# Relative-position attention: the projection of the values in the loop's first four steps, in place of among the first raw scores

## The edit

The projection of pair p of batches no longer follows a raw group ahead of the loop; it stands in step p of the loop, behind the scores of the next step. Its additions on VectorE stand in the same step, behind the addition of positions and the inversion. The instructions and their data are the same.

```diff
-    VALUES_AFTER = range(HALF - 1, FIRST - 4, 4)
@@ TensorE
             for kind, number in early:
                 (place_queries, place_keys, raw)[kind](number)
-                if kind == RAW and number in VALUES_AFTER:
-                    project_values(VALUES_AFTER.index(number))
...
             for n in range(N + 4):
                 if n + 1 < N:
                     scores(n + 1)
+                if n < s.PAIRS:
+                    project_values(n)
                 if 2 <= n < N + 2:
                     turn_weights(n - 2)
@@ VectorE
                 if kind == RAW and number % 3 == 1:
                     copy_raw(number)
-                if kind == RAW and number in VALUES_AFTER:
-                    copy_v(VALUES_AFTER.index(number))
             for n in range(N + 5):
                 if n < N:
                     add_positions(n)
                 if 1 <= n < N + 1:
                     invert(n - 1)
-
+                if n < s.PAIRS:
+                    copy_v(n)
                 if n - 5 in COPIED_AFTER:
```

## The computation

```python
h = conv_over_time(x, W) + b                 # 64 batches, 252 steps, 128 channels, context 5
h = relu(batchnorm(h))                       # moments over all batches
x = layernorm(h)
q, k, v = x @ Wq + bq, x @ Wk + bk, x @ Wv + bv      # 8 heads of depth 16
p = pos_emb @ Wp + bp
bd = rel_shift((q + pos_bias_v) @ p.T)[..., :T] * scale
scores = (q + pos_bias_u) @ k.T * scale + bd
h = h + (softmax(scores) @ v) @ Wo + bo
h = h + ffn(layernorm(h))
```

## Where the time went without the edit

| what | value |
|---|---|
| time, median of 3 runs | 306.01 us (305.94 to 306.12) |
| time of the profiled execution | 303.61 us |
| its span, slowest core (all cores) | 301.8 us (296.2 to 301.8) |
| TensorE matmul busy | 271.3 us, 90% |
| VectorE busy | 216.8 us, 72% |
| ScalarE busy | 166.4 us, 55% |
| GpSimd busy | 106.2 us, 35% |
| mean granted clock of TensorE, by core | 0.938 to 0.958 |
| DMA, main queue | 50.14 MB, 56.1% of 16 engines' span |

### Profiler output for the unedited kernel

The page is one execution under the profiler, slowest core; times in us unless marked ns, Lnnn a source line. Parts: engine busy times, 40 slices in busy tenths (PEclk is TensorE's granted clock), DMA queues, the critical chain, the costliest instruction groups (busy, mean ns, idle before and its releaser), DMA issues.

```text
span 301.8 us, 5604 instructions; the slowest of 8 cores (296.2 to 301.8 us)
## 1 busy us (share of the span) xinstructions
PE 271.3 (90%) x1762; PEld 200.3 (66%) x1762; DVE 216.8 (72%) x599; ACT 166.4 (55%) x476; POOL 106.2 (35%) x129
## 2 busy tenths in 40 slices
PE   2999999999999999659698899999899998999980
PEld 2777978888888888534475566666566665666750
DVE  3669699999974003396728469979786879989864
ACT  2262740033030002359554899898989897957762
POOL 8300000004000000331190478547855594655510
PEclk9999999999999999987969579999999999999996
DMA  7980845151000000000479999999999999994013
GB/s 162 264 301 10 244 173 211 60 209 46 3 1 1 2 0 0 1 0 2 139 197 260 255 321 310 298 317 327 265 282 329 325 282 308 291 261 130 1 48 91
DMA packets 40949, 50.75 MB, mean 168 GB/s; under 512 B 2904, under 2 KB 38584, under 8 KB 39992
## 3 DMA queue, kind: packets, MB, share of 16 engines
q1 hardware_dynamic: 40396, 50.14, 56.1%
q10 hardware_dynamic: 524, 0.25, 0.4%
HBM read 28.35 MB, written 18.86 MB: 156 GB/s over the span
## 4 chain that ended last, share of the span: by engine, by line
PE 24%; DMA 8%; DVE 6%; ACT 5%; POOL 4%; issue 3%; SPq 0%; DVEq 0%; ACTq 0%; POOLq 0%
DMA bd<-scratch_scores 8%; PE e_p L1197 7%; PE o_p L1215 6%; PE s_p L1168 5%; ACT e_sb L1286 3%; POOL e_sb L1114 2%; PE raw_p L1152 2%; POOL q_rows L1099 1%; PE o_p L1184 1%; ACT raw_sb L1272 1%; DVE x_neg L1354 1%; PE raw_p L1134 1%; DVE q_stack L1417 1%; DVE y L1367 1%; PE raw_p L1237 1%
## 5 line engine op out<-in xcount | busy, mean ns | idle before, releaser
L1114 POOL TENSOR_TENSOR e_sb<-e_sb,inverse 128x504 f32<-128x504 f32 x64 | 65.7, 1031 | 51.6 <-DVE inverse L1343 51.5
L348 PE MATMUL gram_p<-x_parts 128*128 128x512 f32 (+1 forms) x312 | 77.7, 357 | 0.0
L1286 ACT ACTIVATE e_sb<-x_neg,neg_max 128x252 f32<-128x252 f32 x128 | 63.8, 504 | 14.2 <-DVE neg_max L1354 12.7
L348 PEld LDWEIGHTS gram_p<-x_parts 128*128 128x128 f32 x312 | 58.4, 188 | 10.6 <-issue 1.3
L1354 DVE CUSTOM_DVE_ANT_0 x_neg<-s_p,bd 128x252 f32<-128x252 f32 x128 | 48.1, 414 | 11.8 <-DMA bd<-scratch_scores 6.8
L1197 PE MATMUL e_p<-ident,e_sb 128*128 128x128 f32 x256 | 42.5, 290 | 3.9 <-DVE e_t L995 2.3
L995 DVE COPY e_t<-e_p 128x512 f32<-128x512 f32 x56 | 38.2, 683 | 9.0 <-PE o_p L1215 7.0
L351 PE MATMUL gram_p<-x_parts 128*128 128x512 f32 x104 | 41.1, 395 | 0.0
L1215 PE MATMUL o_p<-e_t,v_sb 128*32 128x128 f32 x512 | 40.7, 281 | 0.2 <-ACT e_t L995 0.2
L1272 ACT ACTIVATE raw_sb<-raw_p 128x272 f32<-128x272 f32 x110 | 37.1, 391 | 6.9 <-PE raw_p L1134 6.9
L1197 PEld LDWEIGHTS e_p<-ident,e_sb 128*128 128x128 f32 x256 | 28.8, 144 | 14.6 <-issue 5.6
(11 more groups left out here) (177 smaller groups left out, 346.4 us busy)
## 6 DMA issues: line engine op xcount, KB each, us to landing
scratch_scores<-raw_sb SPq DMA_DIRECT2D x32, 544.0 KB, 6.9
bd<-scratch_scores SPq DMA_DIRECT2D x32, 504.0 KB, 8.1
x_raw<-in_x_chunks SPq DMA_DIRECT2D x4, 1536.0 KB, 8.5
q_stack<-parts SPq DMA_DIRECT2D x18, 128.0 KB, 5.9
x_raw<-in_x_chunks SPq DMA_DIRECT2D x2, 768.0 KB, 9.6
x_raw<-in_x_chunks SPq DMA_DIRECT2D x1, 1280.0 KB, 12.6
x_in<-in_x_own SPq DMA_DIRECT2D x4, 256.0 KB, 8.9
p_stack<-pos_parts SPq DMA_DIRECT2D x24, 32.0 KB, 1.8
```

The costliest lines, as they stand in the source:

```text
L348: nc.tensor.matmul(gram_p[bank][:, 0:2 * lags * s.D], high, data[:, t + lag:t + lag + lags, :, :].rearrange("p t a c -> p (t a c)"), start ...
L1114: nc.gpsimd.tensor_tensor(data, data, inverse[:, n % E_SLOTS, :].unsqueeze(2).to_broadcast([s.TT, 2, s.T]), ALU.mult).then_inc(normed, 1)
L1286: nc.scalar.activation(e_sb[:, n % E_SLOTS, a, 0:s.T], x_neg[:, n % 2, a, :], ACT.Exp, scale=-1.0, bias=neg_max[:, n % 2, a:a + 1], accum_ ...
```

## Measured

The edit cost 2.2% of the run time.

The changed kernel takes 312.75 us (median of 4 runs, 311.66 to 313.61) against 306.06 us of the kernel before; the ratio is 1.0219, with a 95% interval of 1.0167 to 1.0271. Measured again later, beside new runs of the kernel before, it takes 308.64 us against 306.33 us: 1.0096, 1.0042 to 1.0150. It is slower in both. The size is not settled: the two ratios say 1 and 2%, and their intervals, 0.4 to 1.5% and 1.7 to 2.7%, do not meet. Medians in this document take every run, while the ratios leave out runs in a slower state of the chip, where some of the cores show a lower granted clock, so a median of 306.58 us can stand beside a ratio of 1.0017.

What follows compares the result with a forecast made beforehand. It took TensorE's queue and the copies behind it to set the pace from 148 to 175 us. Terms of -2.6 + 2.4 - 1.0 = -1.2 us gave 304.8 us, range 302.0 to 308.3.

Steps and rivals of the forecast that it cites:

- the loop starts 2.6 us earlier: Ahead of the loop: 5.4 us of TensorE work leaves, but the first band's load limits the earlier start to 2.6 us.
- the projections give back 2.4 us in the loop: In the loop: three projections, 3.3 us, find 0.87 us of idle TensorE between 165 and 170 us, costing 2.4 us.
- The case given for the other side: Loop start waits for the band, slow projections and copies add 6.0 us: about 308.5 us; slower by over 0.2%, chance 0.35.
- 1.0 us from earlier stores and a better clock: Around the loop's start: raw scores stored sooner and a shorter stretch at half clock gain 1.0 us together.
- The stretch at half clock that the forecast meant: In the loop, 170 to 175 us, clock 0.50: work in TensorE's gaps should shorten it, part of a 1.0 us gain.

## Afterwards

### Why the forecast of a gain was wrong

**The main cause.** The change makes the kernel slower because VectorE takes its instructions in order, and the change puts the copy of the values, which waits for TensorE's projection, between two additions of positions at the very start of the loop. The projection stands behind the next step's scores, two raw groups and two matmuls that place keys, all at half clock, and takes 1.91 us itself. So VectorE sits idle for 2.97 us and copies for 0.88 us, and the additions of steps 0 and 1 are 4.5 us apart instead of 0.7 us (on the slowest core of each profile: 168.23 - 163.69 against 165.33 - 164.65). The later raw groups and the loads of the position scores are paced by these steps. Between 170 and 180 us the DMA system is 0.84 busy where it was 1.02 (medians of eight cores), which is 1.8 us of transfers not made in 10 us. From 180 to 260 us it is full in both kernels. The changed kernel is 4.5 us late at step 1, makes part of it up at a granted clock of 1.00 between 170 and 175 us, where the kernel before has 0.50, and is 1.8 us late at step 8; at step 60 it is 3.3 us late (1.6 and 1.5 us in the profile of the second measurement). The core in the middle (the median of the eight cores' spans) of the profiled run is 3.1 us longer (304.2 against 301.1 us), and 3.1 us again when measured a second time (303.1 against 300.0 us). That the delay is kept because the DMA system is full afterwards is argued from these shares, and what adds to it between steps 8 and 60 in the first profile was not isolated.

That the place of the copy is the cause is shown: with nothing changed but the copy set one step later, behind the next addition, the time is 306.58 us, 1.0017 times that of the kernel before beside it (0.9962 to 1.0073), the DMA share 0.99, and TensorE is still at half clock for 17.1 us. The core in the middle takes 300.4 us there (300.2 us before), and the highest of its seven compared runs, 301.5 us, stays under the lowest of eight of the changed kernel, 301.6 us. The Trainium skill ("PSUM — Partial Sum Buffer", Engine vs sequencer instructions) states that VectorE's queue is strictly first in, first out. The traces agree: the scores of step 1 are computed by about 164.1 us on the slowest core, and their addition starts at 168.23 us, behind the copy that waits; on all eight cores of every trace with values in the loop, additions and copies stand in the order of the program.

**Step "the loop starts 2.6 us earlier": wrong, it starts 0.5 us later.** It was bounded by the landing of the first band of position scores, and that was the wrong wait: in the changed kernel the band has landed at 161.1 us and the first addition starts at 163.3 us (medians of eight cores), on every core behind TensorE's first scores. 5.4 us of TensorE's work did leave the stretch ahead of the loop, but the rest of that stretch slowed by as much. With the value matmuls between the raw groups the granted clock of the slowest core rose again, to 0.83 between 155 and 160 us and 1.00 between 160 and 165 us; without them it stays at 0.50 from about 148 to 168 us, and in the median core for 20.5 us. The first addition comes at 163.3 us against 162.8 us. With no values projected anywhere it still comes at 162.9 us, and with the projection's matmuls put back at their old places, and nobody using them, at 162.0 to 162.9 us. The forecast carried over durations that were measured beside the very work it took away. It also read the chain of waits short: on the slowest core the chain runs through two copies of values and not one, the second from 161.58 us:

```profile
161.58 0.79 DVE v_sb L1412 x4
```

That copy too left the stretch, and the start came no sooner.

The Trainium skill ("TensorE: Matmul & The Clock Gate", What's actually happening) describes the clock as throttled by default and released by TensorE's recent activity, in two states. This case's traces show the two states, 0.50 and 1.00, and that taking matmuls out keeps the lower one longer.

**Step "the projections give back 2.4 us in the loop": the wrong quantity was summed.** It set TensorE's work (4.4 us, the first projection hidden in the wait for the band) against TensorE's idle time. What counted was VectorE's order and the moment of the DMA issues. On the slowest core TensorE's three later projections took 1.0 to 1.2 us each, close to the 1.09 us assumed. The first was not hidden: it started at 165.48 us, 1.8 us after the first addition, and took 1.91 us, and behind it VectorE lost 2.97 us. The case given for the other side named the copies between two additions, was held the less likely one, and came to 308.5 us. That this is near the second measurement (308.64 us, the first is 312.75 us) is luck: its loop starts behind the band and sooner than before, and its three later projections take 2.00 us each at half clock, and neither happened.

**Step "1.0 us from earlier stores and a better clock": wrong in sign.** The stores are issued no earlier in substance (the fourth at 156.3 against 156.6 us), the eighth 3.6 us later (172.2 against 168.6 us; medians of eight cores), and the clock was at half for 20.5 us against 13.7 us between 146 and 180 us. The stretch at half clock that the forecast meant did go, 1.00 in place of 0.50 between 170 and 175 us; a longer one ahead of the loop took its place.

**How much the clock counts by itself.** It decides how long the wait lasts, not whether there is one. With the projection's matmuls issued also at their old places, the wait in step 0 falls from 2.97 to 1.57 us, steps 0 and 1 are 3.1 us apart in place of 4.5 us, step 8 is on time (180.2 against 180.3 us), and the time is 305.09 us (0.9996, 0.9945 to 1.0048), although TensorE does 5.4 us more. Without any values TensorE is at half clock even longer, 23.9 us, and the core in the middle loses nothing (299.8 against 300.2 us). So on the middle core half clock ahead of the loop costs nothing by itself, and the wait at full clock little (300.9 against 300.2 us); the two together cost 3.1 us. This does not hold for the slowest core: the kernel without any values has no wait in its loop and still takes 309.34 us, 1.0136 times the kernel before (1.0061 to 1.0212), as its slowest core lies 7.4 us above the middle one, against 2.8 us in the kernel before. With the projection's matmuls put back ahead of its loop, unread, it is 1.0051 (0.9998 to 1.0105). That the long stretch at half clock adds a loss of its own on the slowest core is therefore not ruled out.

**What stays open.** The first measurement (1.0219) and the second (1.0096) of the same kernel do not have overlapping intervals. In the first, the middle core took 304.2 us in the profiled run and 305.1 to 306.4 us in the three others, beside 301.1 us in the profile of the kernel before, so that 3.1 us is the least that it shows. In the first profile the slowest core lies 7.6 us above the middle one, in the second 2.5 us (305.0 against 302.5 us). Part of this is visible: the slowest core of the first has a second stretch at half clock from 273.8 to 284.0 us. It stands beside a gap in TensorE's work, 8.04 us busy of 10, as the stretches of that core show (the kernel before has no such stretch in its slowest core, and 9.54 and 10.00 us busy from 260 to 280 us):

```profile
260.00:270.00 10.00, 9.82 (x95) 6.61 (x94) 7.43 (x34) 7.99 (x32) 5.19 (x6) 1.00 1.00 280
270.00:280.00 10.00, 8.04 (x47) 5.29 (x48) 7.97 (x30) 4.97 (x20) 5.08 (x5) 0.69 0.89 227
280.00:290.00 10.00, 10.00 (x66) 5.97 (x64) 5.92 (x24) 5.12 (x18) 4.11 (x4) 0.80 0.08 26
```

Such stretches, between 260 and 285 us, fall on one of eight cores in the profile of the kernel before, on two of the changed one and on none when it was measured again, on three without any values, on two with the unread matmuls added to the changed kernel, on none with the copy one step later. Whether the change makes them more frequent was not isolated. About 3 us of the middle core are the change's; what the slowest core adds to that was not found.

### What to carry to other kernels

When work moves into a loop, look for the engine that consumes it, and place the consumer behind that engine's next critical instruction: here moving one copy a step later took the ratio to the kernel before from 1.0096 or more to 1.0017, equal within its interval. Before taking TensorE's work out of a stretch, ask what granted clock the rest will run at, since a duration read beside that work need not hold without it. Where the DMA system is full for most of a loop, look whether a change lets it run dry near the loop's start: here it was 0.84 busy in place of 1.02 for 10 us, and at step 60 the changed kernel was still 1.5 to 3.3 us late. And read the middle core beside the slowest: a loss of 3.1 us was clear in it while the ratios of the slowest one differed by more than 1%.

### What the runs showed of the hardware

TensorE's rows can show it busy without a gap and the clock still stays low: 5.00 of 5.00 us busy between 150 and 160 us in the changed kernel, at a granted clock of 0.50 throughout. With the value matmuls issued ahead of the loop as well, the same column also reads 5.00 us in both stretches, and the clock is at 0.86 and 1.00. The busy time, whose ends are modelled, did not tell the two apart.

Matmuls that nobody reads, 5.4 us by the durations of the kernel before, were free or better: with the changed loop its first step came at 162.9 us with them and at 163.3 and 163.1 us without, and with no values in the loop at 162.0 us with them and 162.9 us without.
